# Expert rows of both combinations loaded into rooms of their own, and a result stored in six pieces

## The chip, the cores and the metric

One core of a Trainium2 chip runs the kernel. The time is the device time of one execution in microseconds (us), and a kernel's time is the median of its runs. The engines are TensorE (PE, its weight loads PEld), VectorE (DVE), ScalarE (ACT), GpSimd (POOL) and SyncE (SP). SP computes nothing here: it issues transfers in the order of its program and waits between them. The transfers themselves run on 16 DMA engines.

## The reference

The kernel computes two layers of a graph network on N = 3125 nodes with D = 256 features. Each layer adds a graph attention and a mixing step to x, and then a mixture of experts. The rest of the layers is left out here:

```python
def reference(x, src, dst, ...):
    edge_index = jnp.stack([src, dst])
    xn = _layernorm(x, axis=-1)
    x = x + _L0_gnn_ref(xn, edge_index, ...) + _L0_mix_ref(xn[None], ...)[0]
    x = x + _L0_ffn_ref(_layernorm(x, axis=-1)[None], ...)[0]
    xn = _layernorm(x, axis=-1)
    x = x + _L1_gnn_ref(xn, src, dst, ...) + _L1_mix_ref(xn[None], ...)[0]
    x = x + _L1_ffn_ref(_layernorm(x, axis=-1)[None], ...)[0]
    return x
```

In a mixture each node goes to the two best of 8 experts (a matrix of 256 x 512, a gelu, a matrix of 512 x 256). The first layer weights the two results, the second adds them as they are.

## The kernel before

The nodes lie as 25 tiles of 125 partitions (NT = 25, P = 125); `m.xs` holds x in this form, a row of 256 floats per node. `program` runs the stages one after the other: the tables and the edge sums of layer 0, `experts` for layer 0 ("ffn0"), the edge sums of layer 1, `finish1`, and `experts` for layer 1 ("ffn1").

`experts` sorts the pairs of node and expert into 56 blocks of 128 rows, each for one expert. For each block GpSimd gathers the rows (L1185), TensorE multiplies by both matrices (L1241, L1251), VectorE adds the bias (L1400), and GpSimd scatters the result rows to `m.yrows` in HBM (L1190): the best expert's result of a node in its first half of N rows, the second best's in the other half.

What follows the last scatter is called a combination here: for each node both result rows are read back and added to `m.xs`. The nodes are taken in five groups of C = 5 tiles; a group's load consists of two halves (best and second best), each a transfer of 125 partitions by 5 rows of 1 KB. `copy_rows` (L2226) splits each such transfer into one of 112 and one of 13 partitions, so a group's load is four DMAs and a group's store two. `halves(u, x)` names the room in SBUF for half x of group u. The rooms lie in `w2`, the room of the second matrices, which is idle by then, and there are two pairs of them: group u uses pair u % 2, and `yy_in[u % 2]` counts its arrivals.

There are two combinations. In ffn0 the class `Combine` does it: VectorE adds the weighted halves (L1547), takes statistics (L1552), and after 10, 18 and 25 tiles works out means and deviations (up to L1559); ScalarE normalises the tiles (L1587) into `xn`, which lies in slot 0 of `w1`, TensorE turns and multiplies them (L1619, L1629), and SP stores the rows of the next edge stage's table. SP's order in `Combine.sync`: load groups 0 and 1, and then for each u wait until VectorE has used up group u, load group u + 2, and store table rows of group u - 2. In ffn1 the combination is the end of the program: VectorE adds the two halves (L1422, two additions per tile), and SP loads and stores in turn, the next group's load behind the store of the group whose pair it takes over. Before either combination SP waits (L1149) until the last scatter has landed. The semaphore `used` counts the tiles that VectorE is done with.

Of the kernel before, what the change touches and what calls it, by code (L numbers as in the profile page):

```python
# [18 lines left out]
N, E = 3125, 50000  # L19
# [998 lines left out]
def experts(nc, m, tag, gb, W1, b1, W2, b2, weighted, jobs, out, follow=None):  # L1018
# [5 lines left out]
    SX, SW, SY = 4, 4, 4  # L1024
    WARM_ROUTES, WARM_BLOCKS = 16, 9
    with Stage(nc) as c:
        def sb(n, s, d=F32):
# [64 lines left out]
        w2_rows = w2[:, :, :, :].rearrange("p e k d -> p (e k) d")  # L1092

        def halves(u, x):
            at = (u % 2 * 2 + x) * C
            return w2_rows[0:P, at:at + C, :]


        loaded, w2_in, b2_in, b1_in, jobs_in, rows_stored, out_stored = [
# [8 lines left out]
        y_out = [sem(f"_y_out{s}") for s in range(SY)]  # L1108
        yy_in = [sem(f"_yy_in{s}") for s in range(2)]
        flipped, flat, hidden, bent, made, summed, halved, used = [  # L1110
# [16 lines left out]
        with nc.Block() as block:  # L1127
            @block.sync
            def _(sp):
# [20 lines left out]
                if after is not None:  # L1150
                    after.sync(sp)
                for i in range(0, NT if out is not None else 0, C):
                    u = i // C
                    if u >= 2:
                        sp.wait_ge(used, i - C)
                    for x in range(2):
                        copy_rows(sp, halves(u, x), m.yrows[x * N:(x + 1) * N, :].rearrange("(p t) d -> p t d", p=P)[:, i:i + C, :], yy_in[u % 2])
                    if u >= 1:
                        sp.wait_ge(used, i)
                        copy_rows(sp, out.rearrange("(t p) d -> p t d", p=P)[:, i - C:i, :], m.xs[:, i - C:i, :], out_stored)  # L1160
                if out is not None:
                    sp.wait_ge(used, NT)
                    copy_rows(sp, out.rearrange("(t p) d -> p t d", p=P)[:, NT - C:NT, :], m.xs[:, NT - C:NT, :], out_stored)
                    sp.wait_ge(out_stored, 32 * (NT // C))

# [135 lines left out]
            def _(v):  # L1301
# [114 lines left out]
                for i in range(0, NT if out is not None else 0, C):  # L1416
                    u = i // C
                    v.wait_ge(yy_in[u % 2], 64 * (u // 2 + 1))
                    for t in range(i, i + C):
                        x = row_of(m.xs, t)  # L1420
                        for h, done in ((0, halved), (1, used)):
                            v.tensor_tensor(x, x, halves(u, h)[:, t - i, :], ALU.add).then_inc(done, 1)  # L1422
                            if h == 0:
                                v.wait_ge(halved, t + 1)
# [37 lines left out]
class Combine:  # L1462
# [8 lines left out]
    def __init__(self, nc, m, c, halves, room, jobs_in, loads):  # L1471
# [10 lines left out]
        self.xn = room.rearrange("p (s d) -> p s d", d=D)  # L1482
        self.yy_in = [sem(f"yy_in{i}") for i in range(2)]
        (self.first, self.shifted_set, self.used, self.counted, self.chain, self.normed, self.turned, self.staged, self.rowed,
# [5 lines left out]
    def sync(self, sp):  # L1490
# [3 lines left out]
        def load(u):  # L1494
            for x in range(2):
                copy_rows(sp, self.halves(u, x), m.yrows[x * N:(x + 1) * N, :].rearrange("(p t) d -> p t d", p=P)[:, u * C:(u + 1) * C, :],
                          self.yy_in[u % 2])

# [3 lines left out]

        load(0)
        load(1)
        for u in range(NT // C):
            if u + 2 < NT // C:
                sp.wait_ge(self.used, (u + 1) * C)
                load(u + 2)
            if u >= 2:
                store(u - 2)  # L1510
        for u in range(NT // C - 2, NT // C):
            store(u)
# [24 lines left out]
    def vector(self, v):  # L1537
# [3 lines left out]
        def add(t, x):  # L1541
            u = t // C
            if t % C == 0 and x == 0:
                v.wait_ge(self.yy_in[u % 2], 64 * (u // 2 + 1))
            if x == 1:
# [916 lines left out]
```

## Time and profile before

| | us |
|---|---|
| median of 3 runs | 1877.23 |
| lowest, highest | 1872.51, 1879.56 |
| the profiled execution | 1874.21 |
| its span | 1872.5 |
| PE busy | 1518.0 (81%) |
| DVE busy | 1154.5 (62%) |
| POOL busy | 1009.8 (54%) |
| ACT busy | 658.4 (35%) |

The profile shows one execution; its times count from the start of the span. A busy share is a mean over many stages. The two combinations are short stretches, 934.6 to about 1004 us and 1828.0 us to the end, in which TensorE is idle at first or throughout.

### The profile page before, as it was taken

The numbers are of one execution on the slowest core, as the hardware profiler recorded it, in microseconds if no ns is written. First come the engines' busy times: TensorE is split into PE (matmuls) and PEld (weight loads), VectorE is DVE, ScalarE is ACT, GpSimd is POOL, SyncE is SP. The second block draws the span as 40 slices with busy tenths as digits, with TensorE's granted clock in tenths as the row PEclk, the third lists the DMA queues.
The fourth block names the chain that finished last, engine by engine and source line by source line (L and its number), as shares of the span: only waits on it lengthen the run. The fifth ranks groups of instructions, "written<-read, shape, count | busy, mean of one in ns | idle before, by whom it ended". The sixth has DMA issues, their size and how long they took to land. (4 is left out here: it accounts for less than half of the span.)

```text
span 1872.5 us, 33346 instructions
## 1 busy us (share of the span) xinstructions
PE 1518.0 (81%) x9468; PEld 1261.2 (67%) x9468; DVE 1154.5 (62%) x3311; ACT 658.4 (35%) x2160; POOL 1009.8 (54%) x1093
## 2 busy tenths in 40 slices
PE   5488888898898968999845887878888867899990
PEld 4355656687775657999823776766666656799990
DVE  7586767775686662222174988878888888412214
ACT  4432222234334653333234334533233236432320
POOL 3577776777771003555404777777777721255540
PEclk9699999899999989999968999999999985999995
DMA  6533333344340056676563444444444304677657
GB/s 143 145 106 106 107 104 83 106 107 108 106 107 25 1 190 199 208 214 211 151 164 95 108 110 109 109 109 109 109 109 109 107 5 138 187 214 213 212 165 208
DMA packets 147994, 244.17 MB, mean 130 GB/s; under 512 B 53370, under 2 KB 83369, under 8 KB 147559
## 3 DMA queue, kind: packets, MB, share of 16 engines
q0 software_dynamic: 48384, 134.19, 26.0%
q1 hardware_dynamic: 97306, 106.27, 19.4%
q10 hardware_dynamic: 2124, 1.54, 0.4%
q8 instruction: 85, 1.39, 0.3%
q14 instruction: 95, 0.77, 0.1%
HBM read 210.48 MB, written 31.21 MB: 129 GB/s over the span
## 5 line engine op out<-in xcount | busy, mean ns | idle before, releaser
L683 POOL DMA_INDIRECT es_rows<-table,eall x784 | 746.1, 952 | 336.6 <-issue 235.0
L703 PE MATMUL bank<-es_msg,es_one 128*125 128x264 f32 x976 | 255.1, 406 | 88.9 <-DVE es_msg L826 88.8
L703 PE MATMUL bank<-es_rows,es_won 128*125 x976 | 262.5, 415 | 70.2 <-DVE es_won L823 69.7
L766 ACT ACTIVATE es_oneT<-bank 125x512 bf16<-125x512 f32 x244 | 145.3, 596 | 365.2 <-PE bank L722 364.8
L703 PEld LDWEIGHTS bank<-es_msg,es_one 128*125 128x125 f32 x976 | 177.2, 191 | 126.1 <-DVE es_msg L826 98.3
L703 PEld LDWEIGHTS bank<-es_rows,es_won 128*125 128x125 f32 x976 | 185.6, 200 | 104.2 <-issue 76.6
L1400 DVE TENSOR_TENSOR xT<-bank,xT 128x256 f32<-128x256 f32 x112 | 47.5, 424 | 327.1 <-PE bank L1251 327.1
L1294 ACT ACTIVATE xT<-bank,ffn_b1s 128x128 f32<-128x128 f32 x448 | 128.1, 369 | 299.9 <-PE bank L1241 299.9
L1241 PE MATMUL bank<-ffn_xbT,ffn_w 128*128 128x128 f32 x1792 | 219.6, 276 | 0.0
L1251 PE MATMUL bank<-ffn_w,xT 128*128 x896 | 211.6, 379 | 0.0
L1241 PEld LDWEIGHTS bank<-ffn_xbT,ffn_w 128*128 128x128 f32 x1792 | 210.4, 193 | 0.1
L1190 POOL DMA_INDIRECT yrows<-xT,ffn_dst_i x112 | 110.7, 988 | 182.0 <-DVE xT L1400 182.0
L1251 PEld LDWEIGHTS bank<-ffn_w,xT 128*128 128x128 f32 x896 | 161.8, 190 | 17.4
L1185 POOL DMA_INDIRECT ffn_xb<-xrows,ffn_src_i x112 | 108.7, 971 | 110.7 <-DVE ffn_dst_i L1379 77.2
L816 DVE TENSOR_TENSOR es_one<-nodes,bank 128x500 bf16 (+1 forms) x244 | 162.5, 666 | 3.2 <-issue 2.2
L826 DVE TENSOR_TENSOR es_msg<-es_rows,bank 128x1024 f32<-128x1024 f32 x122 | 148.5, 1218 | 3.0 <-ACT bank L753 0.5
L846 DVE TENSOR_TENSOR es_z<-es_rows,es_near 128x4 f32<-128x4 f32 (+1 forms) x244 | 42.7, 175 | 152.3 <-ACTq L778 148.8
L809 DVE TENSOR_TENSOR acc<-acc,bank 125x258 f32 (+1 forms) x244 | 104.1, 427 | 8.1 <-PE bank L703 3.8
L722 PE MATMUL bank<-es_ident,es_one 128*125 128x128 bf16 x976 | 101.0, 227 | 1.6 <-DVE es_one L816 1.2
L722 PEld LDWEIGHTS bank<-es_ident,es_one 128*125 128x125 bf16 x976 | 87.8, 141 | 19.4 <-issue 15.5
L711 PEld LDWEIGHTS bank<-es_stage,es_oneT 125*128 125x128 bf16 x976 | 62.2, 99 | 43.0 <-issue 6.5
L823 DVE TENSOR_TENSOR es_won<-es_one,bank 128x500 f32<-128x500 bf16 x122 | 81.6, 669 | 13.0 <-ACT bank L749 12.7
(447 smaller groups left out, 2338.7 us busy)
## 6 DMA issues: line engine op xcount, KB each, us to landing
ffn_w<-in_L_ffn_W SPq DMA_DIRECT2D x112, 512.0 KB
es_rows<-table,eall POOLq DMA_INDIRECT x784
ffn_w<-yrows SPq DMA_DIRECT2D x20, 560.0 KB
ffn_w<-in_L_ffn_W SPq DMA_DIRECT2D x2, 4096.0 KB
xrows<-acc SPq DMA_DIRECT2D x10, 560.0 KB
table<-acc SPq DMA_DIRECT2D x5, 577.5 KB
table<-acc SPq DMA_DIRECT2D x5, 564.4 KB
out_x<-xs SPq DMA_DIRECT2D x5, 560.0 KB
```

The lines of the kernel that those rows point to most:

```text
L683: pool.indirect_dma_start(rows[:, q % R, w, :], None, m.table[H], bass.IndirectOffsetOnAxis(ap=m.eall[:, at:at + 1], axis=0)).then_inc(gat ...
L703: ins = pe.matmul(sum_banks[p % 2][0:P, 0:W], left, right, start=(w == 0), stop=(w == BW - 1))
L722: ins = pe.matmul(at, flags, ident[:, :], start=True, stop=True)
L766: a.activation(oneT[:, p % 2, :], turn_bank[0:P, :], ACT.Copy).then_inc(kept, 1)
L809: v.tensor_tensor(acc, acc, sum_banks[p % 2][0:P, 0:W], ALU.add).then_inc(added, 1)
L816: v.tensor_tensor(one[:, p % O, :, :], nodes, own, ALU.is_equal).then_inc(marked, 1)
L826: v.tensor_tensor(msg[:, p % 2, :, 0:D].rearrange("p w (h x) -> p w h x", h=H), rows_of(p, 0, D).rearrange("p w (h x) -> p w h x", h=H), w ...
L1185: pool.indirect_dma_start(xb[:, j % SX, :], None, m.xrows, bass.IndirectOffsetOnAxis(ap=src_i[:, j:j + 1], axis=0)).then_inc(x_in[j % SX], 16)
L1190: pool.indirect_dma_start(m.yrows, bass.IndirectOffsetOnAxis(ap=dst_i[:, j:j + 1], axis=0), y[:, j % SY, :], None).then_inc(y_out[j % SY], 16)
L1241: ins = pe.matmul(hidden_banks[s][:, h * 128:(h + 1) * 128], w1[:, j % SW, k, h * 128:(h + 1) * 128], xbT[:, s, k, :], start=(k == 0), sto ...
L1251: ins = pe.matmul(out_banks[s][:, 0:D], hT[:, s, h, :], w2[:, bass.ds(e, 1), h, :].rearrange("p a d -> p (a d)"), start=(h == 0), stop=(h ...
L1294: ins = a.activation(hT[:, s, h, :], hidden_banks[s][:, h * 128:(h + 1) * 128], ACT.Gelu, bias=b1s[:, j % SW, h:h + 1])
```

## The change

All rooms become distinct. In ffn1 groups 0 to 2 lie in `w2` and groups 3 and 4 in `m.xT` (`spare_rows`); in ffn0, where `m.xT` is written during the combination, groups 0 to 2 lie in `w2`, group 3 in slots 1 to 3 of `w1` (`w1_rows`), and group 4 takes over the room of group 0. Each group has a semaphore of its own. SP issues all loads first (in ffn0 it waits once, before group 4, for five used tiles) and then the stores. In ffn1 the result is stored after 5, 10, 15, 20, 23 and 25 tiles instead of after every five.

```diff
+    STORES = (5, 10, 15, 20, 23, NT)
...
+        w1_rows = w1[:, 1:SW, :, :].rearrange("p s k h -> p (s k h)")
+
         def halves(u, x):
-            at = (u % 2 * 2 + x) * C
-            return w2_rows[0:P, at:at + C, :]
-
+
+            n = 2 * u + x
+            if n < 6:
+                return w2_rows[0:P, n * C:(n + 1) * C, :]
+            if out is not None:
+                return spare_rows[0:P, (n - 6) * C * D:(n - 5) * C * D].rearrange("p (t d) -> p t d", d=D)
+            if n < 8:
+                return w1_rows[0:P, (n - 6) * C * D:(n - 5) * C * D].rearrange("p (t d) -> p t d", d=D)
+            return w2_rows[0:P, (n - 8) * C:(n - 7) * C, :]
...
-        yy_in = [sem(f"_yy_in{s}") for s in range(2)]
+        yy_in = [sem(f"_yy_in{u}") for u in range(NT // C)]
...
-                for i in range(0, NT if out is not None else 0, C):
-                    u = i // C
-                    if u >= 2:
-                        sp.wait_ge(used, i - C)
-                    for x in range(2):
-                        copy_rows(sp, halves(u, x), m.yrows[x * N:(x + 1) * N, :].rearrange("(p t) d -> p t d", p=P)[:, i:i + C, :], yy_in[u % 2])
-                    if u >= 1:
-                        sp.wait_ge(used, i)
-                        copy_rows(sp, out.rearrange("(t p) d -> p t d", p=P)[:, i - C:i, :], m.xs[:, i - C:i, :], out_stored)
                 if out is not None:
-                    sp.wait_ge(used, NT)
-                    copy_rows(sp, out.rearrange("(t p) d -> p t d", p=P)[:, NT - C:NT, :], m.xs[:, NT - C:NT, :], out_stored)
-                    sp.wait_ge(out_stored, 32 * (NT // C))
+                    for u in range(NT // C):
+                        for x in range(2):
+                            copy_rows(sp, halves(u, x), m.yrows[x * N:(x + 1) * N, :].rearrange("(p t) d -> p t d", p=P)[:, u * C:(u + 1) * C, :],
+                                      yy_in[u])
+                    low = 0
+                    for high in STORES:
+                        sp.wait_ge(used, high)
+                        copy_rows(sp, out.rearrange("(t p) d -> p t d", p=P)[:, low:high, :], m.xs[:, low:high, :], out_stored)
+                        low = high
+                    sp.wait_ge(out_stored, 32 * len(STORES))
...
-        load(0)
-        load(1)
+        for u in range(NT // C - 1):
+            load(u)
+        sp.wait_ge(self.used, C)
+        load(NT // C - 1)
         for u in range(NT // C):
-            if u + 2 < NT // C:
-                sp.wait_ge(self.used, (u + 1) * C)
-                load(u + 2)
-            if u >= 2:
-                store(u - 2)
-        for u in range(NT // C - 2, NT // C):
             store(u)
```

VectorE's waits change from `yy_in[u % 2]` with a growing count to `yy_in[u]` with 64.

SP's instructions in the first combination, from group 1's second half on, before the change. `ffn0_w2` is a room in `w2`, the sizes are partitions by elements, and a name in "waits" is that of the semaphore's first owner, since stages reuse them; here it is the count of used tiles.

```order
L2228 DMA ffn0_w2<-yrows 112x1280
L2229 DMA ffn0_w2<-yrows 13x1280
L2228 DMA ffn0_w2<-yrows 112x1280 [waits mix0_gkept]
L2229 DMA ffn0_w2<-yrows 13x1280
L2228 DMA ffn0_w2<-yrows 112x1280
L2229 DMA ffn0_w2<-yrows 13x1280
L2228 DMA ffn0_w2<-yrows 112x1280 [waits mix0_gkept]
L2229 DMA ffn0_w2<-yrows 13x1280
```

The same place after the change, where `ffn0_w1` is the room of group 3 and `es0_b_far_set` the count of used tiles.

```order
L2231 DMA ffn0_w2<-yrows 112x1280
L2232 DMA ffn0_w2<-yrows 13x1280
L2231 DMA ffn0_w2<-yrows 112x1280
L2232 DMA ffn0_w2<-yrows 13x1280
L2231 DMA ffn0_w2<-yrows 112x1280
L2232 DMA ffn0_w2<-yrows 13x1280
L2231 DMA ffn0_w1<-yrows 112x1280
L2232 DMA ffn0_w1<-yrows 13x1280
L2231 DMA ffn0_w1<-yrows 112x1280
L2232 DMA ffn0_w1<-yrows 13x1280
L2231 DMA ffn0_w2<-yrows 112x1280 [waits es0_b_far_set]
L2232 DMA ffn0_w2<-yrows 13x1280
```

Groups 2 and 3 have no wait ahead of them any more, and group 4 waits for the first five tiles instead of for fifteen.

SP's instructions in the last combination before the change, from the first store on; `mix0_hkept` is the count of used tiles.

```order
L2228 DMA out_x<-xs 112x5x256 [waits mix0_hkept]
L2229 DMA out_x<-xs 13x5x256
L2228 DMA ffn1_w2<-yrows 112x1280 [waits mix0_hkept]
L2229 DMA ffn1_w2<-yrows 13x1280
L2228 DMA ffn1_w2<-yrows 112x1280
L2229 DMA ffn1_w2<-yrows 13x1280
L2228 DMA out_x<-xs 112x5x256 [waits mix0_hkept]
L2229 DMA out_x<-xs 13x5x256
```

The same place after the change, from the last half of the last group's load on; `mix0_added` is now the count of used tiles.

```order
L2231 DMA xT<-yrows 112x1280
L2232 DMA xT<-yrows 13x1280
L2231 DMA out_x<-xs 112x5x256 [waits mix0_added]
L2232 DMA out_x<-xs 13x5x256
L2231 DMA out_x<-xs 112x5x256 [waits mix0_added]
L2232 DMA out_x<-xs 13x5x256
L2231 DMA out_x<-xs 112x5x256 [waits mix0_added]
L2232 DMA out_x<-xs 13x5x256
L2231 DMA out_x<-xs 112x5x256 [waits mix0_added]
L2232 DMA out_x<-xs 13x5x256
L2231 DMA out_x<-xs 112x3x256 [waits mix0_added]
L2232 DMA out_x<-xs 13x3x256
```

Ten halves stand ahead of all stores now, and the last group is stored in a piece of three tiles and, behind these rows, one of two.

## Rows read from the trace of the kernel before

**Rows 1.** Chain of waits from 1819 us on: start, us, what.

```profile
1831.01 9.86 DMA ffn_w<-yrows
...
1843.38 6.40 DMA ffn_w<-yrows
...
1857.10 6.17 DMA ffn_w<-yrows
```

**Rows 2.** Waits in both combinations: engine, line, for whom: us, times, longest us.

```profile
DVE xs L1422 <- DMA ffn_w<-yrows: 21.8, 5, 10.8
...
DVE xs L1547 <- DMA ffn_w<-yrows: 13.5, 2, 10.8
...
ACT ffn_w L1587 <- DVE ct_shift L1559: 32.5, 1, 32.5
```

**Rows 3.** DMA issues of the whole span: tiles, queue, count, KB each.

```profile
ffn_w<-yrows SPq DMA_DIRECT2D x20, 560.0 KB
...
out_x<-xs SPq DMA_DIRECT2D x5, 560.0 KB
...
ffn_w<-yrows SPq DMA_DIRECT2D x20, 65.0 KB
```

**Rows 4.** Timeline, first combination: start, us, engine, line, operation [idle before <-releaser].

```profile
934.59 0.35 SPq L2228 DMA_DIRECT2D ffn_w<-yrows  x1
...
942.63 2.07 DVE L1547 SCALAR_TENSOR_TENSOR xs<-ffn_w,cw,xs 125x256 f32<-125x256 f32 x5 [10.82 <-DMA ffn_w<-yrows]
...
948.32 0.30 SPq L2228 DMA_DIRECT2D ffn_w<-yrows  x1
...
955.75 0.88 DVE L1547 SCALAR_TENSOR_TENSOR xs<-ffn_w,cw,xs 125x256 f32<-125x256 f32 x2 [2.66 <-DMA ffn_w<-yrows]
...
966.37 0.30 SPq L2228 DMA_DIRECT2D ffn_w<-yrows  x1
...
999.47 0.30 SPq L2228 DMA_DIRECT2D table<-acc  x1
```

**Rows 5.** Timeline of SP's queue, last combination.

```profile
1828.04 0.36 SPq L2228 DMA_DIRECT2D ffn_w<-yrows  x1
...
1831.01 0.41 SPq L2229 DMA_DIRECT2D ffn_w<-yrows  x1
...
1841.07 1.44 SPq L2228 DMA_DIRECT2D ffn_w<-yrows  x1
...
1867.39 0.32 SPq L2228 DMA_DIRECT2D out_x<-xs  x1
1867.75 0.48 SPq L2229 DMA_DIRECT2D out_x<-xs  x1
```

**Rows 6.** Timeline of VectorE, last combination: the five groups of ten sums.

```profile
1836.07 4.06 DVE L1422 TENSOR_TENSOR xs<-xs,ffn_w 125x256 f32<-125x256 f32 x10 [10.80 <-DMA ffn_w<-yrows]
1840.89 4.06 DVE L1422 TENSOR_TENSOR xs<-xs,ffn_w 125x256 f32<-125x256 f32 x10 [0.75 <-DMA ffn_w<-yrows]
1849.81 4.06 DVE L1422 TENSOR_TENSOR xs<-xs,ffn_w 125x256 f32<-125x256 f32 x10 [4.87 <-DMA ffn_w<-yrows]
1856.24 4.06 DVE L1422 TENSOR_TENSOR xs<-xs,ffn_w 125x256 f32<-125x256 f32 x10 [2.37 <-DMA ffn_w<-yrows]
1863.30 4.06 DVE L1422 TENSOR_TENSOR xs<-xs,ffn_w 125x256 f32<-125x256 f32 x10 [3.00 <-DMA ffn_w<-yrows]
```

**Rows 7.** Busy time by windows, last combination: the last three are clock, DMA share, GB/s.

```profile
1829.00:1840.50 11.50, 0.00 (x0) 0.00 (x0) 3.89 (x10) 0.00 (x0) 0.00 (x0) 0.51 0.87 223
1840.50:1864.50 24.00, 0.00 (x0) 0.00 (x0) 12.84 (x33) 0.00 (x0) 0.00 (x0) 0.50 0.93 267
1864.50:1868.00 3.50, 0.00 (x0) 0.00 (x0) 2.73 (x8) 0.00 (x0) 0.00 (x0) 0.50 0.00 0
1868.00:1871.00 3.00, 0.00 (x0) 0.00 (x0) 0.00 (x0) 0.00 (x0) 0.00 (x0) 0.50 0.73 213
...
1850.00:1850.50 0.50, 0.00 (x0) 0.00 (x0) 0.47 (x2) 0.00 (x0) 0.00 (x0) 0.50 1.08 436
```

More of the change, by code:

```diff
@@ L1417, in _ @@
                     u = i // C
-                    v.wait_ge(yy_in[u % 2], 64 * (u // 2 + 1))
+                    v.wait_ge(yy_in[u], 64)
                     for t in range(i, i + C):
@@ L1482, in __init__ @@
         self.xn = room.rearrange("p (s d) -> p s d", d=D)
-        self.yy_in = [sem(f"yy_in{i}") for i in range(2)]
+        self.yy_in = [sem(f"yy_in{u}") for u in range(NT // self.C)]
         (self.first, self.shifted_set, self.used, self.counted, self.chain, self.normed, self.turned, self.staged, self.rowed,
@@ L1496, in load @@
                 copy_rows(sp, self.halves(u, x), m.yrows[x * N:(x + 1) * N, :].rearrange("(p t) d -> p t d", p=P)[:, u * C:(u + 1) * C, :],
-                          self.yy_in[u % 2])
+                          self.yy_in[u])
         def store(u):
@@ L1543, in add @@
             if t % C == 0 and x == 0:
-                v.wait_ge(self.yy_in[u % 2], 64 * (u // 2 + 1))
+                v.wait_ge(self.yy_in[u], 64)
             if x == 1:
```

## The prediction

> **What bounds the kernel now.** I read the chain of waits first, then the waits of VectorE, then the timelines of VectorE and of SP's queue, and the busy table by windows last. Most of the span is TensorE and VectorE work that the change does not touch; it acts at two places, the combination behind the first layer of experts (in the trace from 934.6 to about 999.5 us) and the one behind the second layer (1828.0 us to the end). In the chain the last 45 us consist mainly of three loads of expert rows, of 9.86, 6.40 and 6.17 us [rows 1]; the reader is to see that a transfer, and not arithmetic, stands ahead of each group of sums. VectorE idles for these rows 21.8 us in five waits in the last combination, and 13.5 us in two waits in the first [rows 2]. Of both sums 10.8 us is the wait for the very first group, which nothing can hide and which the change leaves: its load is issued at the same point as before. So VectorE's own waits leave 11.0 us at the end and 2.7 us in the middle to be had at most.
>
> **The first combination.** Every group is ten additions' worth of rows: two halves of 560 + 65 KB, 1.28 MB together, five groups in each combination [rows 3]. Before, group 2 (counting from 0) is issued only when VectorE has used up group 0, at 948.32 us, and lands at 955.75 us, where VectorE has been idle for 2.66 us [rows 4]; it was ready at 953.09. After the change its four DMAs stand right behind group 1's. SP needs 3.4 us for the first eight issues in the last combination (1828.04 to 1831.42) [rows 5], so the queue is never short of issues. What group 2's landing is then follows from the pace of loads that stand in a row. One value is the distance of groups 0 and 1 in the last combination, which were issued together: 1840.89 - 1836.07 = 4.82 us [rows 6]. That is too kind, since group 1 had nothing behind it. A load with one behind it took 942.63 - 934.59 = 8.04 us from issue to first use, one alone 955.75 - 948.32 = 7.43 us [rows 4]: 0.61 us more. With that the pace is 5.43 us. Group 2 then lands between 942.63 + 2 x 4.82 = 952.27 and 942.63 + 2 x 5.43 = 953.49 us, against 953.09 where it is wanted: a wait of 0 to 0.4 us is left, a gain of 2.66 to 2.26 us. I take 2.4, nearer to the slower pace because more loads now stand behind. Groups 3 and 4 land by 942.63 + 4 x 5.43 = 964.4 us at the latest; VectorE had them without a wait before, when group 4 was issued only at 966.37 [rows 4], later than it lands now. The last group's room is that of group 0, so SP waits once for five finished sums, which VectorE has made by 948.3; behind this wait on SP stand that load and the table stores. It is over 18 us before the time at which the same load was issued before, so it costs nothing.
>
> Does this gain reach the end of the stage? ScalarE waits for VectorE once, 32.5 us, until the first ten means and deviations are there [rows 2], and from then on ScalarE and TensorE run without a further wait for VectorE up to the last table store at 999.47 us [rows 4]. Everything hangs on that one release, so the whole stage moves by the same 2.4 us. The table stores stand behind all loads on SP now, not between them: the first store waits for rows that ScalarE makes only after that release, and by then the loads have been issued. That costs nothing.
>
> **The last combination.** Here I count the time of the 16 DMA engines, because the same bytes must go through in any order. From 1829.0 to 1840.5 they are busy 0.87 x 11.5 = 10.0 us for two groups, so 5.0 us a group. From 1840.5 to 1864.5 it is 0.93 x 24.0 = 22.3 us for three groups and four stores, and for the last store 0.73 x 3.0 = 2.2 us [rows 7]. In sum 34.5 us in a stretch of 42.0 us (1829 to 1871): 7.5 us are gaps. The largest is 3.5 us with no transfer at all, 1864.5 to 1868.0, while VectorE makes its last ten sums of 4.06 us before the last store may start [rows 6, 7]; the others stand where SP waits for a group's sums before it issues the next store and load. After the change the queue holds all ten halves from the start. By the pace above group 4 lands between 1836.07 + 4 x 4.82 = 1855.4 and 1836.07 + 4 x 5.43 = 1857.8 us, its sums are done 4.06 us later, and by then four stores stand in the queue, so the engines never run dry. Ends of the gain: if all gaps go, 7.5 us. But the mean of 16 engines is not the slowest: VectorE could go on only at 1840.89, 1.9 us after the 10.0 us of mean work that began at 1829.0. Of that about 0.5 us is the time from landing to first use; some 1.5 us is one engine behind the others. Before, each empty queue let it catch up. If it falls behind in proportion to the work, 1.5 x 34.5 / 10.0 = 5.2 us of the gaps come back as its lag: 2.3 us gain. If its lag stays 1.5 us, the gain is 6.0. I take 4.8, a little above the middle between 2.3 and 6.0 since the lagging engine has the others out of its way over the last stores.
>
> The sixth store costs SP two issues more (0.32 and 0.48 us, as at 1867.39) [rows 5], which stand beside queued transfers; the last piece is two tiles, 40% of before, and its 1.3 us less of transfer is part of the gaps counted above. Semaphores of their own for the groups cost no instruction on any engine. The rooms in xT and in three slots of w1 are idle by then: SP waits for the last scatter ahead of the first load in both kernels.
>
> What speaks against the change is the order of reads and writes. In 1850.0 to 1850.5, where the end of a store meets the start of a load, the engines moved 436 GB/s, against 223 over the stretch with loads alone [rows 7]. By busy time a store among loads costs (22.3 - 3 x 5.0) / 4 = 1.8 us, and one alone 2.2. After the change all loads go first and all stores after them, so 5 x 0.4 = 2.0 us of this overlap can be lost; the lower end of 2.3 already covers it with a lag that grows less. The Trainium skill, "DMA: Bandwidth & Descriptors", section "Two DMAs through the same engine are not ordered", says that within a queue descriptors start in order, but that an engine's read and write sides are separate and work on different descriptors at a time. By that rule the four places where stores and loads meet shrink to one, and the tail would gain 4.0 instead of 6.0 at an even lag; the 436 GB/s agree with it.
>
> **Sum.** 2.4 + 4.8 = 7.2 us (2.26 + 2.3 = 4.6 to 2.66 + 7.5 = 10.2). The profiled execution took 1874.21 us, its span 1872.5; from it the sum gives 1867.0. The median shown is 1877.23, 3.0 us above it; the mean of these four executions is 1875.9, and from that I get 1868.7, which I give. The lowest of them less 10.2 is 1862.3, the highest (1879.56) less 4.6 is 1875.0.
>
> **Rivals.** (a) The deep queue runs faster than the shallow one. Then VectorE sets the end: from 1836.07 five times 4.06 us and its gaps, 1856.5, and then the last store, 1872.5 - 1867.39 = 5.1 us less 1.3 for its smaller size [rows 5, 6]: an end at 1860.3, a gain of 12.2 + 2.66 = 14.9, 1861.0 us. It needs 9.6 MB in some 29 us, 331 GB/s. For it stands the best half microsecond of 436, against it 267 GB/s on average where loads and stores were already mixed [rows 7]. The Trainium skill, "DMA: Bandwidth & Descriptors", section "Specifications", gives some 358 GB/s as one core's share of HBM, by which an estimate of the transfers is 9.6 MB / 358 GB/s = 26.8 us; the average row does not come near it. Chance 0.10.
>
> (b) The transfers eat the gain of the tail: the lag grows and the overlap of reads and writes is lost, 2.3 - 2.0 = about 0, and only the first combination's 2.4 us stay: 1873.5 us. For it: the lag of 1.5 us after only two groups. Against: the stretch with no transfer at all, 3.5 us, is certain to shrink. Chance 0.15.
>
> (c) Slower: groups do not land in order of issue but share the engines. The place is the first wait of each combination; if all five groups land together, VectorE starts in the last one at 1857.8 instead of 1836.07, makes 20.3 us of sums and stores for 5.1 us: 1883.2, 10.7 us later; in the first it starts 16.3 us later (with four groups in a row, 3 x 5.43) and saves its 2.66: 13.6. Together 24 us: 1900. It decides from the point where the first group lands 3.6 us late on average, half of 7.2. Against it: groups 0 and 1, issued within 3.4 us, were used 4.82 us apart, not together [rows 6]. Chance 0.04.
>
> (d) The loads are not all issued at once: SP is held when much is queued. Behind a store of 625 short rows SP's next load took 1.44 us to issue instead of 0.36 [rows 5]. If SP is held until a group has drained, the queue still holds work at every moment, so the time is that of the forecast; only if it is held until all is drained do the gaps stay: about 1873. Chance 0.03.
>
> **How the numbers follow.** Forecast 0.68, (a) 0.10, (b) 0.15, (c) 0.04, (d) 0.03. What a measurement of this kernel can tell from no change is about 0.5%, 9.4 us. Faster by more than that: all of (a) and the upper end of the forecast, 0.12: 0.22. Slower by more: (c), 0.04. The rest, 0.74, is within 0.5%. The range 1862.3 to 1875.0 holds the forecast and (b), and misses most of (a) and (c).
>
> **What would show it.** The wait of 2.66 us before group 2's first sum gone, the five waits of the last combination down from 21.8 to between 10.8 + 4 x 0.75 = 13.8 and 10.8 + 4 x 1.35 = 16.2 us, with group 4 used first between 1855.4 and 1857.8; no stretch without a transfer from 1829 to the end of the last store, and an end that waits for transfers and no longer for sums. Wrong would be a first group that lands later than 8.1 us after its first issue, or stores that start among the loads.

## The result and the profile after

The changed kernel took 1866.55 us (median of eight runs, 1863.06 to 1869.52), the kernel before in eight runs 1876.03. The ratio is 0.9959 [0.9945, 0.9972], by which it is 7.7 us faster (5.3 to 10.3); the two medians are 9.5 us apart. That is clear of zero and, in its middle, within the 0.5% that the prediction counts as no change. Forecast were 7.2 us less and 1868.7 us.

The two profiled executions differ by less, 1872.5 - 1867.8 = 4.7 us of span, because the one after came 3.25 us later to the first combination (its first load is issued at 937.84 instead of 934.59 us) through code that is the same in both. Over the executions of all kernels below this point lies between 929.7 and 938.6 us. So each combination is measured from its own first load here. From that load to the end of the span the last combination took 1872.5 - 1828.04 = 44.46 us before and takes 1867.8 - 1830.87 = 36.93 us now: 7.5 us less. From the first load to the last table store the first combination took 999.47 - 934.59 = 64.88 us and now takes 63.94: 0.9 us less. The stretch between them is the same within 0.6 us. The three issues on SP after the change that these differences start or end at:

```profile
937.84 0.35 SPq L2231 DMA_DIRECT2D ffn_w<-yrows  x1
...
1001.78 0.30 SPq L2231 DMA_DIRECT2D table<-acc  x1
...
1830.87 0.36 SPq L2231 DMA_DIRECT2D ffn_w<-yrows  x1
```

VectorE's five groups of sums in the last combination (timeline: start, us, engine, line, operation, idle before and what ended it), which answer to [rows 6]:

```profile
1838.56 4.07 DVE L1429 TENSOR_TENSOR xs<-xs,ffn_w 125x256 f32<-125x256 f32 x10 [10.47 <-DMA ffn_w<-yrows]
1843.74 4.07 DVE L1429 TENSOR_TENSOR xs<-xs,ffn_w 125x256 f32<-125x256 f32 x10 [1.12 <-DMA ffn_w<-yrows]
1848.88 4.07 DVE L1429 TENSOR_TENSOR xs<-xs,ffn_w 125x256 f32<-125x256 f32 x10 [1.07 <-DMA ffn_w<-yrows]
1853.83 4.07 DVE L1429 TENSOR_TENSOR xs<-xs,xT 125x256 f32<-125x256 f32 x10 [0.89 <-DMA xT<-yrows]
1858.49 4.06 DVE L1429 TENSOR_TENSOR xs<-xs,xT 125x256 f32<-125x256 f32 x10 [0.59 <-DMA xT<-yrows]
```

The first wait is about as long as before, and the four behind it are 0.6 to 1.1 us instead of up to 4.9. The groups are used 4.66 to 5.18 us apart. VectorE's waits for the rows (engine, line, for whom: us, times, longest), which answer to [rows 2]:

```profile
DVE xs L1429 <- DMA ffn_w<-yrows: 12.7, 3, 10.5
...
DVE xs L1429 <- DMA xT<-yrows: 1.5, 2, 0.9
...
DVE xs L1550 <- DMA ffn_w<-yrows: 11.3, 2, 10.9
```

With both kinds of rooms the last combination waits 14.2 us instead of 21.8, and the first 11.3 instead of 13.5. SP's queue in the last combination, answering to [rows 5]: the last of 20 loads, then the second issue of each of the first three stores.

```profile
1838.75 0.40 SPq L2232 DMA_DIRECT2D xT<-yrows  x1
...
1843.03 2.60 SPq L2232 DMA_DIRECT2D out_x<-xs  x1
...
1848.20 5.92 SPq L2232 DMA_DIRECT2D out_x<-xs  x1
...
1854.57 3.03 SPq L2232 DMA_DIRECT2D out_x<-xs  x1
```

All loads are issued in 8.3 us. Then SP is held 2.6, 5.9 and 3.0 us in issues that otherwise take 0.4 to 0.5. No gap in the transfers comes of it, as their windows show (start:end, us, busy time of PE, PEld, DVE, ACT, POOL, then clock, DMA share, GB/s), answering to [rows 7]:

```profile
1833.00:1854.00 21.00, 0.00 (x0) 0.00 (x0) 11.86 (x31) 0.00 (x0) 0.00 (x0) 0.50 1.03 263
1854.00:1857.00 3.00, 0.00 (x0) 0.00 (x0) 2.86 (x8) 0.00 (x0) 0.00 (x0) 0.50 0.99 299
1857.00:1863.00 6.00, 0.00 (x0) 0.00 (x0) 4.76 (x13) 0.00 (x0) 0.00 (x0) 0.50 1.03 354
...
1864.00:1865.00 1.00, 0.00 (x0) 0.00 (x0) 0.00 (x0) 0.00 (x0) 0.00 (x0) 0.50 1.01 337
1865.00:1865.50 0.50, 0.00 (x0) 0.00 (x0) 0.00 (x0) 0.00 (x0) 0.00 (x0) 0.50 0.74 256
1865.50:1866.00 0.50, 0.00 (x0) 0.00 (x0) 0.00 (x0) 0.00 (x0) 0.00 (x0) 0.50 0.22 76
1866.00:1866.50 0.50, 0.00 (x0) 0.00 (x0) 0.00 (x0) 0.00 (x0) 0.00 (x0) 0.50 0.05 16
...
1831.50:1866.50 35.00, 0.00 (x0) 0.00 (x0) 19.48 (x50) 0.00 (x0) 0.00 (x0) 0.50 0.98 274
```

From the first load to the last store the engines' mean share is 0.98. (A share adds up the times of packets, so that it can come out a little above 1.) Their work is 0.98 x 35.0 = 34.3 us, about what was counted before (34.5 in 42.0 us); of 7.5 us of gaps 0.7 is left. While the loads run the engines move 263 GB/s, and from 1857 us on, with stores only, 354.

In the first combination the wait for group 2 is gone, and 0.43 us is left in front of group 1:

```profile
945.92 2.07 DVE L1550 SCALAR_TENSOR_TENSOR xs<-ffn_w,cw,xs 125x256 f32<-125x256 f32 x5 [10.86 <-DMA ffn_w<-yrows]
950.98 0.88 DVE L1550 SCALAR_TENSOR_TENSOR xs<-ffn_w,cw,xs 125x256 f32<-125x256 f32 x2 [0.43 <-DMA ffn_w<-yrows]
```

ScalarE's release, the start of its first normalised tile, comes 24.42 us behind the first load instead of 26.85: 2.4 us earlier, as forecast. Before and after:

```profile
961.44 1.09 ACT L1587 ACTIVATE ffn_w<-xs,ct_shift,rstd 125x256 f32<-125x256 f32 x2 [32.48 <-DVE ct_shift L1559]
...
962.26 1.09 ACT L1590 ACTIVATE ffn_w<-xs,ct_shift,rstd 125x256 f32<-125x256 f32 x2 [30.05 <-DVE ct_shift L1562]
```

But by the first table store only 0.9 us of it is left. What lies between is TensorE's start, in the timeline of TensorE before:

```profile
962.10 1.17 PE L1619 MATMUL bank<-ident,ffn_w 125*128 125x125 f32 x4 [30.86 <-ACT ffn_w L1587]
963.34 2.48 PE L1629 MATMUL bank<-w_node,xT 128*125 128x336 f32 x4
...
965.86 1.29 PE L1629 MATMUL bank<-w_node,xT 128*125 128x336 f32 x4
```

and after:

```profile
962.91 1.17 PE L1622 MATMUL bank<-ident,ffn_w 125*128 125x125 f32 x4 [28.43 <-ACT ffn_w L1590]
964.15 2.57 PE L1632 MATMUL bank<-w_node,xT 128*125 128x336 f32 x4
966.52 0.62 PE L1622 MATMUL bank<-ident,ffn_w 125*128 125x125 f32 x2
966.94 2.45 PE L1632 MATMUL bank<-w_node,xT 128*125 128x336 f32 x4
...
969.52 1.29 PE L1632 MATMUL bank<-w_node,xT 128*125 128x336 f32 x4
```

The same four matmuls take 2.5 or 1.3 us. Before, one group is slow, after, two. The granted clock of TensorE (the third number from the right) was 0.50 (1.2 GHz) until 965 us and 1.00 (2.4 GHz) from 966 us before:

```profile
965.00:966.00 1.00, 1.00 (x5) 0.58 (x4) 1.00 (x4) 0.00 (x0) 0.00 (x0) 0.71 0.00 0
966.00:967.00 1.00, 1.00 (x6) 0.57 (x5) 1.00 (x4) 0.94 (x4) 0.00 (x0) 1.00 0.00 0
```

After, it was 0.50 until 969 and 1.00 from 970 us:

```profile
968.00:969.00 1.00, 1.00 (x3) 0.56 (x2) 1.00 (x4) 0.45 (x1) 0.00 (x0) 0.50 0.00 0
969.00:970.00 1.00, 1.00 (x5) 0.72 (x4) 1.00 (x4) 0.28 (x2) 0.00 (x0) 0.79 0.00 0
970.00:971.00 1.00, 1.00 (x6) 0.68 (x5) 1.00 (x4) 0.98 (x4) 0.00 (x0) 1.00 0.00 0
```

TensorE had been idle some 30 us in both and began only 0.81 us later after the change; the clock rose some 4 us later. The 1.5 us lost between release and store are the second slow group, 2.45 - 1.29 = 1.16 us, and the slower turns beside it. Whether the change makes the clock rise later, or one execution does, a single pair can't tell; the executions below can (table under "The clock").

### The profile page after: what moved, and what is told of

Its sections match the earlier page's. It is cut to its first block and busy times, and to the rows that moved or that the text cites. A ratio compares the mean times of both kernels' runs of the same rounds, so it can differ in the third digit from the quotient of the medians.

```text
span 1867.8 us, 33348 instructions
## 1 busy us (share of the span) xinstructions
PE 1521.4 (81%) x9468; PEld 1263.8 (68%) x9468; DVE 1155.1 (62%) x3311; ACT 657.8 (35%) x2160; POOL 1009.5 (54%) x1093
```

## The experiments

**Which half of the change does what.** `e1_combine_only` puts the last combination back, `e2_tail_only` the first.

```diff
 # e1_combine_only, halves and SP's program of ffn1
+            if out is not None:
+                n = u % 2 * 2 + x
...
+                        i = u * C
+                        if u >= 2:
+                            sp.wait_ge(used, i - C)
...
+                        if u >= 1:
+                            sp.wait_ge(used, i)
+                            copy_rows(sp, out..., m.xs[:, i - C:i, :], out_stored)
...
 # e2_tail_only, halves and Combine.sync
+            if out is None:
+                n = u % 2 * 2 + x
...
-        for u in range(NT // C - 1):
-            load(u)
-        sp.wait_ge(self.used, C)
-        load(NT // C - 1)
+        load(0)
+        load(1)
+        for u in range(NT // C):
+            if u + 2 < NT // C:
+                sp.wait_ge(self.used, (u + 1) * C)
+                load(u + 2)
...
```

> Only the first combination is changed; the last one keeps two pairs of rooms and stores between the loads. Theory G (the gain is the gaps of the DMA engines in the last combination, plus VectorE's wait for group 2 in the first, less what TensorE's clock gives back): no wait before group 2's first sum; from the first load's issue to ScalarE's first normalised tile 24.4 us as in the changed kernel (26.9 before); from the first load's issue to the last table store between 62.5 and 63.9 us (64.9 before), depending on when the granted clock rises behind that release; the last combination from first issue to the end of the span 44.5 us as before; in all 0.9 to 2.4 us faster, ratio 0.9987 to 0.9995. Rival H (half of the measured 7.7 us comes from the first combination, hidden in the trace by a late start): ratio 0.998.

> Only the last combination is changed. Theory G: from the first load's issue to the end of the span 36.9 us as in the changed kernel (44.5 before), 7.5 us faster, ratio 0.9960; the first combination as before, 64.9 us from first issue to last table store. Rival H: ratio 0.998. Rival L (the DMA engines that fall behind eat part of the gain in most executions, and the profiled one was lucky): 39 to 40 us in the last combination, ratio 0.997.

`e1_combine_only` gave 0.9979 [0.9968, 0.9989], 3.9 us less (2.1 to 6.0), and `e2_tail_only` 0.9958 [0.9944, 0.9972], 7.9 us less. By its ratio alone the first is what rival H named (0.998), though its interval holds the 2.4 us that the release is earlier; the second is not (0.998 lies outside its interval). The profile of the first shows a release 24.72 us behind the first load, a table stage 1.1 us shorter than before, and a last combination of 43.99 us. The profile of `e2_tail_only` shows 38.07 us for it and a release at 27.13. So the larger part is the last combination, and the parts work each by itself. That the sum, 11.8 us, is above the 7.7 of the whole is within the intervals.

**The sixth piece.** `e3_five_stores` stores five pieces.

```diff
-    STORES = (5, 10, 15, 20, 23, NT)
+    STORES = (5, 10, 15, 20, NT)
```

> The changed kernel with the result stored in five pieces instead of six. Theory G: when the last ten sums end, the queue still holds the fourth store, so it makes no difference whether three tiles stand in it 1.6 us earlier: the last combination takes 36.9 to 37.3 us and the time is that of the changed kernel within 0.3 us, ratio to before 0.996. Rival S (the smaller last piece is what shortens the end): 1.3 us longer, 38.2 us.

It gave 0.9952 [0.9938, 0.9965], and a last combination of 36.81 us against 36.93: the sixth piece brings nothing that shows. After the change the last sum ends at 1862.6 us and the engines stay full until 1865 us (the window above), so the last piece waits behind others, whatever its size. Its profile tells of the clock too, though nothing was changed there: its release is at 24.52 us, as after, but only the first group of matmuls is slow (2.50, then 1.29 us), and the last table store is issued at 62.58 us, 2.3 us earlier than before. In this execution the clock rises as soon behind the first tile as before (3.5 us), and nearly the whole gain of the first combination arrives.

**The order of loads and stores.** Four kernels change which queue stores stand in, and behind what. In `e4_stores_act` ScalarE issues them, whose work is done by then, so they need not stand behind the loads:

```diff
-                    low = 0
-                    for high in STORES:
-                        sp.wait_ge(used, high)
-                        copy_rows(sp, out..., m.xs[:, low:high, :], out_stored)
-                        low = high
...
+                if out is not None:
+                    start = 0
+                    for upto in STORES:
+                        a.wait_ge(used, upto)
+                        copy_rows(a, out..., m.xs[:, start:upto, :], out_stored)
+                        start = upto
```

`e9_act_late` adds one wait ahead of these stores, so that ScalarE's queue begins only when all loads have landed:

```diff
+                    a.wait_ge(yy_in[NT // C - 1], 64)
                     start = 0
```

`e12_mix_sp` mixes on SP's one queue: loads 0 to 2, a store, load 3, a store, load 4, and the other stores. `e5_store_once` stores everything at the end.

```diff
 # e12_mix_sp
+                    for u in range(3):
+                        fetch(u)
                     low = 0
                     for high in STORES:
...
+                        if high <= 2 * C:
+                            fetch(high // C + 2)
 # e5_store_once
+    STORES = (NT,)
```

> The changed kernel with the six stores of the last combination issued by ScalarE on its own queue, so that a store no longer stands behind all loads. Theory G (the same bytes go through the same 16 engines, which have no gaps any more): stores run among the loads, groups 2 to 4 land later by up to 5 us, the end stays within 1 us of the changed kernel: 36 to 38 us. Rival O (the order of reads and writes matters: all loads before all stores loses overlap): 2 us or more shorter than 36.9, so below 35. Rival C (sharing the engines delays the sums, and the sums then set the end): above 38.5.

> The stores of the last combination on ScalarE's queue, but none before the last group of loads has landed, so that reads and writes are in the order of the changed kernel. Theory O (the 2.2 us come from stores that run among the loads): the last combination takes 36.5 us or more, as with SP's stores or a little longer, since the queue is empty when the loads end. Rival 2Q (a second queue is faster in itself, or SP's held issues were the cost): 35 us or less.

> The changed kernel with SP's order in the last combination mixed: loads of groups 0 to 2, first store, load of group 3, second store, load of group 4, then the other stores, all on SP's one queue and in the rooms of the changed kernel. Theory O (stores among loads overlap reads and writes, whichever queue they come from): between 34.5 and 36.3 us. Rival 2Q (only a second queue lets the engines take up stores and loads at a time; on one queue they go in turn): 36.5 to 37.5 us as in the changed kernel. Rival W (SP, which waits for sums between its issues, lets the queue run dry as before): above 38 us.

> The changed kernel with the whole result stored at once behind the last sum: no store stands in the queue before, and none meets a load. This prices 3.2 MB of stores that stand in a row. Group 4's sums end about 31.7 us after the first load's issue, as in the changed kernel. If stores in a row cost what the isolated store before cost (2.2 us each, as the prediction took it): 11 us of transfer, 31.7 + 11 + about 3 for start and end = 45.7 us for the last combination. If they run at the pace that the changed kernel shows between its stores (1.7 to 1.75 us each): 8.7 us, 43.4 us in all.

| | ratio [95%] | last combination, us |
|---|---|---|
| after | 0.9959 [0.9945, 0.9972] | 36.93 |
| `e4_stores_act` | 0.9943 [0.9929, 0.9957] | 34.71 |
| `e9_act_late` | 0.9984 [0.9971, 0.9996] | 42.44 |
| `e12_mix_sp` | 0.9956 [0.9941, 0.9972] | 37.95 |
| `e5_store_once` | one execution, 1878.97 us | 47.61 |

The windows of `e4_stores_act` (loads alone, loads and stores, the rest, the whole):

```profile
1833.00:1844.00 11.00, 0.00 (x0) 0.00 (x0) 7.78 (x20) 0.00 (x0) 0.00 (x0) 0.50 1.02 253
1844.00:1853.00 9.00, 0.00 (x0) 0.00 (x0) 7.00 (x20) 0.00 (x0) 0.00 (x0) 0.50 1.03 342
1853.00:1860.50 7.50, 0.00 (x0) 0.00 (x0) 4.67 (x13) 0.00 (x0) 0.00 (x0) 0.50 0.96 328
...
1827.00:1863.00 36.00, 0.00 (x0) 0.00 (x0) 19.45 (x50) 0.00 (x0) 0.00 (x0) 0.52 0.90 267
```

and its queues from 1844 to 1853 us (packets, MB, share of the 16 engines; q1 is SP's, q10 ScalarE's):

```profile
q1 hardware_dynamic: 564, 2.33, 78.5%
q10 hardware_dynamic: 754, 0.75, 24.3%
```

Stores move beside loads, and in that stretch the engines move 342 GB/s instead of 263. Group 4 is used first 26.79 us behind the first load, not later than after the change (27.62); over the four executions with these stores it is 27.9 us, over five with stores on SP 27.9. So the stores cost the loads nothing that shows. The same bytes are 0.90 x 36.0 = 32.4 us of work instead of 34.3. The Trainium skill, "DMA: Bandwidth & Descriptors", section "Queues, rings and completion order", says that a DMA engine takes turns between the queues that it has work for, a packet at a time; the two rows agree in so far as packets of both queues move in one stretch; they can't show the single turns. Three later kernels that keep these stores (`e8_act_warm`, `e11_act_warm_less`, `e13_act_warm_fit`, below) take 36.00, 36.27 and 36.46 us, so the first was the best of four, and their mean is 35.9 us, against 37.4 for five executions with stores on SP behind the loads (36.93, 36.81 and 38.07 above, 38.04 and 37.30 in `e6_warm` and `e10_warm_less` below): 1.5 us. The two sets don't overlap, but the nearest two are only 0.35 us apart.

`e9_act_late` shows that it isn't ScalarE's queue as such: with the same queue, begun when the loads are through, the last combination is 7.7 us longer than in `e4_stores_act`, and far longer than expected (36.5 us or a little more). Its stores move at 282 GB/s,

```profile
1858.00:1869.00 11.00, 0.00 (x0) 0.00 (x0) 3.11 (x9) 0.00 (x0) 0.00 (x0) 0.50 0.95 282
```

not 354 as in the queue that was filled ahead of them. Each store there takes ScalarE about 2.15 us to issue (1860.16 to 1862.31, for one), about as long as 0.64 MB at 282 GB/s (2.3 us). `e5_store_once` has one pair of issues for everything and 313 GB/s (1863 to 1872 us). Whether the issue or the transfer sets that pace, these runs don't tell. Its 47.61 us lie above both expected values; the transfers behind its last sum are 0.78 x 14.0 = 10.9 us of work (1862 to 1876 us), the 2.2 us a store of one that stands alone. On SP's one queue (`e12_mix_sp`) mixing saves no time: two stores stand ahead of the last loads, group 4 is used first 29.97 us behind the first load instead of 27.62, and the last stores then stand alone at the end (second row; the first is the whole):

```profile
1826.00:1865.00 39.00, 0.00 (x0) 0.00 (x0) 19.48 (x50) 0.00 (x0) 0.00 (x0) 0.50 0.85 246
...
1857.00:1862.00 5.00, 0.00 (x0) 0.00 (x0) 2.95 (x8) 0.00 (x0) 0.00 (x0) 0.50 0.63 193
```

Yet its work is 0.85 x 39.0 = 33.2 us. Added up over half-us windows it is 33.3 us, in the five executions with all stores behind the loads 34.1 to 35.1, in the four with stores on ScalarE's queue 32.2 to 33.4. So mixed on one queue the same bytes cost less work too, which speaks against rival 2Q; what is lost again is gaps, 1.9 us in these last 5.0 us alone. What the second queue adds is that a store need not wait in SP's order, and SP's loads need not wait for sums.

**The clock.** The nine profiled executions without extra work on TensorE show what a late clock costs (in us: the release and the last table store behind the first load, the time between them, and the rise to 1.00 behind TensorE's first tile, from windows of 0.5 us):

| | release | last table store | between | rise |
|---|---|---|---|---|
| before | 26.85 | 64.88 | 38.03 | 3.5 |
| `e2_tail_only` (old order) | 27.13 | 65.70 | 38.57 | 4.6 |
| after | 24.42 | 63.94 | 39.52 | 6.5 |
| `e9_act_late` | 23.94 | 63.42 | 39.48 | 6.4 |
| `e1_combine_only` | 24.72 | 63.81 | 39.09 | 5.7 |
| `e5_store_once` | 24.20 | 62.57 | 38.37 | 4.2 |
| `e4_stores_act` | 24.29 | 62.60 | 38.31 | 4.1 |
| `e3_five_stores` | 24.52 | 62.58 | 38.06 | 3.5 |
| `e12_mix_sp` | 24.31 | 62.34 | 38.03 | 3.5 |

The time from release to last store follows the rise: each us later costs half a us, 1.5 us from the earliest to the latest. The rise differs as much among executions of the same first combination (3.5 to 6.5 us) as between before and after, so the pair above met a late one by chance, as far as these show. By the means of the seven with the change and the two without, the release is 2.65 us earlier and the last store 2.3 us (63.0 against 65.3): most of the gain arrives.

If the clock takes that time, keeping it high should give it back. `e6_warm` lets TensorE multiply the identity by itself behind VectorE's first ten tiles, 6 times behind each of the first nine and 22 times behind the tenth, into a bank that nobody reads; `e8_act_warm` is the same with the stores of `e4_stores_act`.

```diff
+        for t in range(1, 11):
+            pe.wait_ge(self.used, t)
+            for _ in range(6 if t < 10 else 22):
+                pe.matmul(m.bank[4][:, 0:128], m.ident[:, :], m.ident[:, :], start=True, stop=True)
```

> The changed kernel with multiplications of the identity on TensorE during the first combination, 6 behind each of the first nine tiles and 22 behind the tenth, into a bank that nothing reads; the computation is unchanged. Theory K (in the first combination the gain is given back in part because the granted clock is at 0.5 when TensorE starts and rises 4.5 to 7.5 us behind the release): with the clock already at 1.0 the first table store comes 8.6 us behind the release instead of 10.8 to 12.3, and the last table store 60.6 us behind the first load's issue instead of 62.9 to 64.3; 2 to 4 us faster than the changed kernel. Rival N (the clock doesn't matter there, ScalarE sets the pace from the start): 62.9 or later, no faster. Rival Q (the dummy work is in the way of the first real tile): release to first table store longer than 12.3 us.

> Both together: the stores of the last combination on ScalarE's queue and TensorE kept busy in the first combination. If the two causes are independent: 60.6 us in the first combination and 34.7 in the last, 2.2 + 2 to 4 us faster than the changed kernel, ratio to before 0.992 to 0.993. Rival: one of them was chance of its run, ratio 0.994 or above.

`e6_warm` gave 0.9953 [0.9936, 0.9969] and `e8_act_warm` 0.9967 [0.9951, 0.9983]; neither is faster than the kernel without the extra matmuls, and the last table store comes 64.9 and 65.1 us behind the first load, later than after the change. The timeline of `e6_warm` shows why, TensorE first:

```profile
949.78 14.01 PE L1619 MATMUL bank<-ident 128*128 128x128 f32 x124
963.63 0.59 PE L1626 MATMUL bank<-ident,ffn_w 125*128 125x125 f32 x4
964.57 1.37 PE L1636 MATMUL bank<-w_node,xT 128*125 128x336 f32 x4 [0.35 <-ACT xT L1598]
```

and ScalarE:

```profile
959.11 1.09 ACT L1590 ACTIVATE ffn_w<-xs,ct_shift,rstd 125x256 f32<-125x256 f32 x2 [30.02 <-DVE ct_shift L1562]
964.05 0.38 ACT L1598 ACTIVATE xT<-bank 128x250 f32<-128x250 f32 x1 [3.84 <-PE bank L1626]
```

The clock was 1.00 and the first matmuls took 1.37 us, but TensorE still had extra ones to do when ScalarE's tiles were ready, and ScalarE waited 3.84 us for it. From TensorE's first real tile to the first table store it took 8.76 us, against 11.67 after the change: the clock was given back, and the surplus of work took it away. So the count was cut: `e10_warm_less` has 3 and 12 for 6 and 22, `e11_act_warm_less` the same with ScalarE's stores, and `e13_act_warm_fit` 3 and 20 with ScalarE's stores.

```diff
-            for _ in range(6 if t < 10 else 22):
+            for _ in range(3 if t < 10 else 20):
```

> As the run with dummy multiplications in the first combination, but 3 behind each of the first nine tiles and 12 behind the tenth instead of 6 and 22, which kept TensorE busy 3.8 us beyond the release. Theory K: TensorE is free at the release and the clock is at 1.0: first table store 8.6 to 9.4 us behind the release (10.9 to 12.3 without dummy work), last table store 60.6 to 61.5 us behind the first load's issue (62.9 to 64.3 without); 1.5 to 3 us faster than the changed kernel, ratio to before about 0.994. Rival N: 62.9 or later.

> The lesser dummy work and the stores on ScalarE's queue together: if the two are independent, 60.6 to 61.5 us in the first combination and 34.7 to 36.0 in the last, ratio to before 0.992 to 0.9935.

> The stores of the last combination on ScalarE's queue, and dummy multiplications that end just when the first normalised tile comes: 3 behind each of the first nine tiles, 20 behind the tenth (12 left TensorE idle for 2.5 us, in which the granted clock fell again). Theory K: clock at 1.0 from the release on, first table store 8.8 to 9.6 us behind the release, last table store 60.6 to 61.8 us behind the first load's issue; the last combination 34.7 to 36.3 us; ratio to before 0.992 to 0.9935. Rival N: first combination 62.9 or later and ratio 0.9945, what the stores on ScalarE's queue give alone.

`e10_warm_less` and `e11_act_warm_less` gave 0.9953 [0.9935, 0.9970] and 0.9946 [0.9927, 0.9965]. Too few now: TensorE was idle 2.47 us before its first real tile, and the granted clock fell right behind it (`e10_warm_less`, windows of 954 to 957 and 958 to 961 us):

```profile
954.00:957.00 3.00, 0.53 (x4) 0.20 (x2) 2.69 (x13) 1.00 (x2) 0.00 (x0) 1.00 0.92 239
...
958.00:961.00 3.00, 3.00 (x8) 1.79 (x7) 3.00 (x9) 1.19 (x4) 0.00 (x0) 0.50 0.05 15
```

Its first two groups of matmuls took 2.45 and 1.74 us, and the last table store came after 62.3 us. In `e13_act_warm_fit` TensorE was idle 0.69 us, and the clock stayed:

```profile
958.90 0.93 PE L1627 MATMUL bank<-ident,ffn_w 125*128 125x125 f32 x4 [0.69 <-ACT ffn_w L1591]
959.89 1.37 PE L1637 MATMUL bank<-w_node,xT 128*125 128x336 f32 x4
...
961.31 1.29 PE L1637 MATMUL bank<-w_node,xT 128*125 128x336 f32 x4
```

All groups are fast, the last table store comes after 60.3 us, 4.5 us earlier than before (64.9), and the kernel took 1860.98 us: 0.9926 [0.9905, 0.9947], by this ratio 13.9 us below the kernel before, and the fastest here. Against `e4_stores_act` (0.9943) the intervals overlap, so the gain of the clock by itself stands on the profile and not on the times. It is not all of the step from 62.6 to 60.3 us: the release came 0.6 us earlier too (23.66 us instead of 24.29). From release to last store it took 36.7 us, in one execution, against 38.0 to 39.5 in the table: 1.4 to 2.8 us.

## Why the prediction was right

The time is inside the range and 2 us from the forecast, and the direction and the two places were right. The terms were less even than their sum.

- **First combination, 2.4 us.** Right up to the release: 26.85 to 24.42 us behind the first load, with the wait for group 2 gone. A small wait for group 1 (0.43 us) appeared instead, and groups 0 and 1 stood 5.1 us apart, between the two paces of the sum. The step that doesn't hold is "the whole stage moves by the same 2.4 us". It reckoned with TensorE's work as if its length were fixed, but TensorE comes out of 30 us of idling at the low clock, and the rise of the clock comes 3.5 to 6.5 us behind its first tile, from one execution to the next. In the profiled execution 0.9 us arrived, in `e3_five_stores` 2.3, by the means 2.3; so the term was of the right size on average, and the profiled pair was unlucky. Whether the earlier release moves the rise as well stays open, with two executions of the old order. A row of the kernel before showed that the length was not fixed: one group of 2.48 us among groups of 1.29.
- **Last combination, 4.8 us (2.3 to 7.5).** Mis-sized: it gained 7.5 us in the profiled pair, and 6.8 in the mean of five executions (37.4) against the two of the old order (44.46 and 43.99). Nearly all gaps went, the upper end of the term. What failed is the lag of the slowest engine, which was let take 1.5 to 5.2 us of the gaps. By the last windows the engines are through at 1865.5 us on average (1865 + 0.5 x (0.74 + 0.22 + 0.05)) and the last of them before 1866.5, so at the end of 34 us of queued work the slowest is not over 1 us behind the mean. The lag after two groups, 1.5 us by the prediction, was none that grows with the work; in that trace the last bytes of the two groups move at 1840.2 us, 1.2 us behind the mean.
- **Price of a store, 1.8 among loads or 2.2 alone.** 0.64 MB at 354 GB/s are 1.8 us: the stores ran alone, but at the price of those among loads. The queue was full; where it was not (`e9_act_late`, `e5_store_once`), 282 and 313 GB/s make 2.3 and 2.0 us. The 2.0 us of overlap that loads before stores were to lose didn't show against the kernel before; the work stayed 34.3 us. The 223 GB/s that the prediction took for loads alone is a mean over the start and the dry end of that stretch; from 1831 to 1838 us the same loads moved 252. What thorough mixing on a second queue is worth, 1.9 us of work in `e4_stores_act` and 1.5 us of time over four executions, is near the 2.0.
- **Rivals.** (a), a faster deep queue, didn't happen for loads: 263 GB/s, and group 4 was used first at 27.6 us behind the first issue, in the forecast's 27.4 to 29.8. (b), the tail's gain eaten, fell with the lag. (c), groups out of order, fell: five groups in a row, 4.7 to 5.2 us apart. (d), SP held when much is queued, did happen, 5.9 us in one issue, and left no gap in the transfers; that was its cheap branch.
- **The marks.** The waits fell to 14.2 us (13.8 to 16.2 were given), no stretch lacked transfers, and the pace says that the stores began at the end of the loads (263 GB/s until 1854 us, 354 from 1857 on). The first group was used 7.69 us behind its issue, below the 8.1 that would have been wrong.

In the profiled pair two errors lie on opposite sides, 1.5 us less and 2.7 us more, which makes the sum look better than its terms. By the means of the executions it is 2.3 + 6.8 = 9.1 us against the 7.2 of the sum, which from the same 1875.9 us gives 1866.8, near the 1866.55 measured: the miss of 2 us is then that of the last combination, the lag that was put too high.

## What to carry to other kernels

Count the work of the DMA engines over the stretch (share times length) and compare it with its length: where they differ by gaps, issuing everything into rooms of its own is worth nearly all of the gaps. Where an engine wakes from a long idle time behind the release that you make earlier, look at its first instructions at the low clock; they may keep part of what you gain in one execution and not in the next, so don't judge by one. A little work ahead of the release, cut to end just before it, gives that time back; too much or too little of it gave none. Stores that may start early belong in another queue than a long row of loads (here 1.5 us).

## What the runs showed of the hardware

- Stores from SBUF to HBM moved 354 GB/s when they stood in the queue ahead of their turn (after the change), 313 GB/s as one large store (`e5_store_once`), and 282 GB/s when each was issued into a queue that held nothing else but stores and began late (`e9_act_late`); loads of 5 KB per partition and half moved 253 to 263 GB/s alone, and loads with stores beside them from the other queue 342 (`e4_stores_act`).
- An issue on SP that takes 0.4 to 0.5 us took up to 5.9 us (1848.20 to 1854.12 us, after the change), while the loads of the last groups were still ahead of it in the queue.
- TensorE's granted clock, after some 30 us idle, rose from 0.50 to 1.00 between 3.5 and 6.5 us behind its first tile, in nine executions with the same instructions there; before the change at 3.5, after at 6.5. Each us later made the stage half a us longer. The clock held through 0.69 us of idling ahead of the first tile (`e13_act_warm_fit`) and was at 0.50 from 958 to 961 us behind 2.47 us of idling (`e10_warm_less`).
- Stores mixed among loads lower the engines' work on the same 9.6 MB: 34.1 to 35.1 us with all stores behind the loads (five executions), 33.3 us mixed on one queue (`e12_mix_sp`), 32.2 to 33.4 us from a second queue (four executions).
